# Third layer of a graph network: the sums by source node with the 0/1 matrix as weights and two float32r terms of the messages as moving data

### What is the reference?

```python
h = relu(layernorm(x))
# layers 1 and 2: mean over neighbours, two 128x128 products, relu; then x = x + result
h = relu(layernorm(x))
m_ij = relu(concat([h[src], h[dst]]) @ W_interact + b_interact)
m_i = segment_sum(m_ij, src, 6250) / sqrt(16)
out = x + (h + relu((h + m_i) @ W_update + b_update))
```

### What does the change do?

`src_hot` becomes the weights of `source_sum` and the message the moving data. The message is held as two float32r terms side by side: ScalarE's relu writes the first (`msg[..., 0, :]`), and a new VectorE operation writes the second, what relu of the sum in PSUM has beyond the first (`low_term`). The 256 columns of a tile give a block's sum with a node to a partition, in two halves. VectorE adds the halves (`whole_sum`), TensorE turns the result (`turn_sum`), and `keep_sum` adds that. The factor 0.25 moves from the message to `src_hot`, whose tiles have 126 columns in place of 125. Some semaphores that are used once are merged into one.

```diff
-                a.activation(src_hot[gi % 6], far, ACT.Relu, scale=-1.0, bias=one_c[:, 0:1]).then_inc(e_srchot, 1)
+                a.activation(src_hot[gi % 6], far, ACT.Relu, scale=-0.25, bias=quarter[:, 0:1]).then_inc(e_srchot, 1)
...
-                a.activation(msg[:, gi % 3, :], ps[:, gi % 4, 0:GW], ACT.Relu, scale=0.25).then_inc(e_msg, 1)
+                a.activation(msg[gi % 3][:, :, 0, :], ps[:, gi % 4, 0:GW].rearrange("p (j f) -> p j f", j=GT), ACT.Relu
+                             ).then_inc(e_msg, 1)
...
             def edge_sum(gi):
                 b, g = divmod(gi, GB)
                 pe.wait_ge(e_rowhot, gi + 1)
                 if gi > 3:
-                    pe.wait_ge(e_msg, gi - 3)
+                    pe.wait_ge(e_low, gi - 3)
...
             def source_sum(gi):
                 b, g = divmod(gi, GB)
-                pe.wait_ge(e_msg, gi + 1)
+                pe.wait_ge(e_low, gi + 1)
                 pe.wait_ge(e_srchot, gi + 1)
                 if g == 0 and b > 1:
-                    pe.wait_ge(e_added, b - 1)
+                    pe.wait_ge(e_whole, 2 * (b - 1))
                 for j in range(GT):
-                    last = t.matmul(ps[:, 4 + b % 2, 0:BN], msg[:, gi % 3, j * P:(j + 1) * P], src_hot[gi % 6][:, j, :],
+                    last = t.matmul(ps[0:BE, 4 + b % 2, 0:2 * D], src_hot[gi % 6][:, j, :],
+                                    msg[gi % 3][:, j, :, :].rearrange("p k f -> p (k f)"),
                                     start=g == 0 and j == 0, stop=g == GB - 1 and j == GT - 1)
                 last.then_inc(e_psum, 1)
+
+            def turn_sum(b):
+                pe.wait_ge(e_whole, 2 * b + 2)
+                if b:
+                    pe.wait_ge(e_added, b)
+                t.transpose(ps[:, 7, 2 * P:2 * P + BN], block_sum[0:BN, :], ident[0:BN, 0:BN]).then_inc(e_turned, 1)
...
                 edge_sum(gi)
+                if g == 4 and b:
+                    turn_sum(b - 1)
...
+            def low_term(gi):
+                dve.wait_ge(e_msg, gi + 1)
+                if gi > 2:
+                    dve.wait_ge(e_psum, gi - 2)
+                v.scalar_tensor_tensor(out=msg[gi % 3][:, :, 1, :],
+                                       in0=ps[:, gi % 4, 0:GW].rearrange("p (j f) -> p j f", j=GT), scalar=0.0,
+                                       in1=msg[gi % 3][:, :, 0, :].bitcast(f32), op0=ALU.max, op1=ALU.subtract
+                                       ).then_inc(e_low, 1)
+
+            def whole_sum(b):
+                dve.wait_ge(e_psum, (b + 1) * GB)
+                if b:
+                    dve.wait_ge(e_turned, b)
+                v.tensor_copy(block_sum[0:BN, :], ps[0:BN, 4 + b % 2, 0:D]).then_inc(e_whole, 1)
+                dve.wait_ge(e_whole, 2 * b + 1)
+                v.tensor_tensor(out=block_sum[0:BN, :], in0=block_sum[0:BN, :], in1=ps[0:BN, 4 + b % 2, D:2 * D],
+                                op=ALU.add).then_inc(e_whole, 1)
+
             def keep_sum(b):
-                dve.wait_ge(e_psum, (b + 1) * GB)
+                dve.wait_ge(e_turned, b + 1)
                 to = hT[:, b * BN:(b + 1) * BN]
-                v.tensor_tensor(out=to, in0=to, in1=ps[:, 4 + b % 2, 0:BN], op=ALU.add).then_inc(e_added, 1)
+                v.tensor_tensor(out=to, in0=to, in1=ps[:, 7, 2 * P:2 * P + BN], op=ALU.add).then_inc(e_added, 1)
...
                 add_rows(gi)
+                if gi:
+                    low_term(gi - 1)
                 if gi + AHEAD < NGR:
                     prepare(gi + AHEAD)
                 if g == AHEAD and b:
+                    whole_sum(b - 1)
+                if g == AHEAD + 1 and b:
                     keep_sum(b - 1)
```

More of the change, by code:

```diff
@@ L10, in gnn_kernel @@
     f16 = mybir.dt.float16
+    f32r = mybir.dt.float32r
     bf16 = mybir.dt.bfloat16
@@ L66, in gnn_kernel @@
     NB = N // BN
+    BE = BN + 1
     TB = 18
@@ L145, in gnn_kernel, with over @@
     with ctx:
+        start = {}
         def sb(name, shape, dt=f32):
+            start[name] = -(-nc.sbuf_base // 32) * 32
             return ctx.enter_context(nc.sbuf_tensor(name, shape, dt))
+        def over(name, of, byte, shape):
+            return nc.alloc_sbuf_tensor_at(name, shape, f32r, offset=start[of] + byte)
         def sem(name):
@@ L190, in gnn_kernel @@
         down_c = sb("down_c", [P, 12])
-        one_c = sb("one_c", [P, 1])
+        quarter = sb("quarter", [P, 1])
         g_node = sb("g_node", [P, 2], i32)
@@ L286, in gnn_kernel @@
         assert o + 4 * MW * P <= HI * SC
-        msg_f = slab_f[0][:, NT * D:NT * D + 3 * GW]
-        assert NT * D + 3 * GW <= HI * SC // 2
-        msg = msg_f.rearrange("p (s n) -> p s n", s=3)
+        assert NT * D + 2 * GW <= HI * SC // 2 and (KU * FH + 2 * GW) * 4 + 24 <= 4 * 3 * KW // 2
+        assert 4 * (NB * D + 6 * GW) <= NT * TERMS * P * 2
+        msg = [over(f"msg_{of}", of, byte, [P, GT, 2, D]) for of, byte in (
+            ("slab0", 4 * NT * D), ("work", -(-4 * KU * FH // 32) * 32), ("table", 4 * (NB * D + 4 * GW)))]
         row_lane = hot_b[:, 0:2 * CAP].rearrange("p (s n) -> p s n", s=2)
@@ L302, in gnn_kernel @@
         brest = tslot[:, :, :].rearrange("p s (t f) -> p s t f", f=D)
-        src_hot = [x[:, :, :].rearrange("p s n -> p (s n)")[:, k * GT * BN:(k + 1) * GT * BN].rearrange(
-            "p (j n) -> p j n", j=GT) for x in (tslot, rest) for k in range(3)]
+        src_hot_r = [over(f"src_hot_{of}", of, 0, [P, 3, GT * BE]) for of in ("tslot", "rest")]
+        src_hot = [x[:, k, :].rearrange("p (j n) -> p j n", j=GT) for x in src_hot_r for k in range(3)]
         l_f = iota_b[:, :].bitcast(f32)
@@ L314, in gnn_kernel @@
         g_hot = scaled[:, D:D + BN]
+        block_sum = scaled[:, 0:D]
         s_const = sem("s_const")
@@ L322, in gnn_kernel @@
         s_diag = sem("s_diag")
-        s_et = sem("s_et")
+        s_once = sem("s_once")
         k_flag = sem("k_flag")
-        k_sum = sem("k_sum")
         s_rounds = sem("s_rounds")
@@ L334, in gnn_kernel @@
         k_placed = sem("k_placed")
+        ONCE_EDGES, ONCE_FLAGS, ONCE_BLOCKS, ONCE_ENDS = 1, 2, 3, 4
         def norm_sems(k):
@@ L361, in gnn_kernel @@
         q_build = sem("q_build")
-        q_need = sem("q_need")
-        q_ends = sem("q_ends")
         q_rows = sem("q_rows")
-        q_vsum = sem("q_vsum")
         q_gate = sem("q_gate")
@@ L414, in gnn_kernel @@
         e_msg = sem("e_msg")
+        e_low = sem("e_low")
+        e_whole = sem("e_whole")
+        e_turned = sem("e_turned")
         e_psum = sem("e_psum")
@@ L690, in _ @@
             numbers(up_c[:, :], [[BN, 12]], 1)
-            p.memset(one_c[:, :], 1.0).then_inc(s_iota, 1)
+            p.memset(quarter[:, :], 0.25).then_inc(s_iota, 1)
             p.iota(down_c[:, :], pattern=[[BN, 12]], base=BN - 1, channel_multiplier=-1,
@@ L1000, in source_hot @@
                     act.wait_ge(e_psum, gi - 5)
-                far = lnw[:, :, :].rearrange("p k t -> p (k t)")[:, 0:GT * BN].rearrange("p (j n) -> p j n", j=GT)
+                far = lnw[:, :, :].rearrange("p k t -> p (k t)")[:, 0:GT * BE].rearrange("p (j n) -> p j n", j=GT)
                 if gi:
@@ L1004, in source_hot @@
                 for j in range(GT):
-                    last = a.activation(far[:, j, :], iota_w[:, 0:BN], ACT.Square,
+                    last = a.activation(far[:, j, :], iota_w[:, 0:BE], ACT.Square,
                                         bias=lane_g[:, gi * GT + j:gi * GT + j + 1])
@@ L1037, in _ @@
                 last = t.matmul(ps[:, 4, h * HG:(h + 1) * HG], ones[0:HG, :], diag[:, h, :], start=True, stop=True)
-            last.then_inc(s_et, 1)
+            last.then_inc(s_once, 1)
             def norm_transpose(S, c):
@@ L1063, in _ @@
             pe.wait_ge(k_flag, 2)
-            t.matmul(ps[:, 7, 0:1], ones[:, :], flag[:, 2:3], start=True, stop=True).then_inc(k_sum, 1)
+            t.matmul(ps[:, 7, 0:1], ones[:, :], flag[:, 2:3], start=True, stop=True).then_inc(s_once, 1)
             pe.wait_ge(s_w, 16 * 11)
@@ L1170, in spread_histogram @@
                 t.matmul(ps[:, 7, 0:HH * TH * HL - half], ones[0:TH * HH, :], flat[:, half:HH * TH * HL],
-                         start=True, stop=True).then_inc(q_need, 1)
+                         start=True, stop=True).then_inc(s_once, 1)
             def first_layer():
@@ L1216, in second_layer @@
                             t.matmul(ps[:, 7, 0:1], ones[:, :], gate[:, 0:1], start=True, stop=True
-                                     ).then_inc(q_vsum, 1)
+                                     ).then_inc(s_once, 1)
                         if s == NS - 1 and u in (11, 14):
@@ L1318, in _ @@
             source_sum(NGR - 1)
+            turn_sum(NB - 1)
             update(NC - 1)
@@ L1357, in _ @@
                 tile_stats(x0, t)
-            dve.wait_ge(s_et, 1)
+            dve.wait_ge(s_once, ONCE_EDGES)
             for h in range(2):
@@ L1454, in _ @@
                                         op0=ALU.mult, op1=ALU.add))
```

(13 more changed lines are left out.)

### What did one profiled run look like?

The page is one execution under the profiler, slowest core; times in us unless marked ns, Lnnn a source line. Parts: engine busy times, 40 slices in busy tenths (PEclk is TensorE's granted clock), DMA queues, the critical chain, the costliest instruction groups (busy, mean ns, idle before and its releaser), DMA issues.

```text
span 1885.1 us, 45388 instructions
## 1 busy us (share of the span) xinstructions
PE 1694.0 (90%) x16778; PEld 1472.1 (78%) x16778; DVE 1432.5 (76%) x5527; ACT 1037.5 (55%) x2015; POOL 1024.9 (54%) x1075
## 2 busy tenths in 40 slices
PE   1606798999999979999999759999999999999998
PEld 1403676888778757777777649999999999999998
DVE  7968998999998335676653558888787777887776
ACT  1715575666667450000000248877777777777776
POOL 3364105656551004566551157777777777777775
PEclk9955999999999999999999879999999999999998
DMA  3005526465553656666666223443443444444442
GB/s 99 1 1 169 211 114 217 151 220 192 178 218 116 255 188 253 238 244 240 239 240 227 59 72 104 104 111 107 123 114 104 112 111 105 111 107 122 115 105 71
DMA packets 135014, 276.48 MB, mean 147 GB/s; under 512 B 21160, under 2 KB 82393, under 8 KB 134794
## 3 DMA queue, kind: packets, MB, share of 16 engines
q1 hardware_dynamic: 98427, 201.82, 31.1%
q0 software_dynamic: 34784, 71.17, 14.2%
q10 hardware_dynamic: 1584, 0.59, 0.1%
HBM read 192.26 MB, written 84.45 MB: 147 GB/s over the span
## 4 chain that ended last, share of the span: by engine, by line
PE 45%; DVE 24%; POOL 16%; issue 8%; DMA 4%; ACT 1%; POOLq 1%; SPq 1%; DVEq 0%
PE ps L1111 23%; POOL cells L810 8%; DVE hot L1595 7%; PE ps L1284 6%; PE ps L1277 5%; PE ps L1295 4%; POOL cell_lo L810 3%; POOL cell_hi L810 3%; DVE hot L1589 3%; PE ps L1097 2%; PE ps L1144 2%; DMA cells<-b_rows,work 2%; DVE keys L1685 1%; DVE keys L1619 1%; DVE keys L1684 1%
## 5 line engine op out<-in xcount | busy, mean ns | idle before, releaser
L1111 PE MATMUL ps<-slab,table 128*128 128x320 bf16 x4704 | 688.0, 300 | 2.5 <-DVE table L1834 2.4
L1111 PEld LDWEIGHTS ps<-slab,table 128*128 128x128 bf16 x4704 | 460.8, 98 | 167.9 <-DVE table L1834 2.9
L900 ACT ACTIVATE slab<-ps 128x980 bf16<-128x980 f32 x256 | 322.4, 1274 | 193.7 <-PE ps L1097 193.6
L810 POOL DMA_INDIRECT cells<-b_rows,work x336 | 319.9, 952 | 102.3 <-issue 96.9
L1284 PE MATMUL ps<-slab 125*128 125x128 bf16 x5496 | 357.1, 219 | 0.2 <-DVE slab L1917 0.2
L1284 PEld LDWEIGHTS ps<-slab 125*128 125x128 bf16 x5496 | 333.3, 98 | 4.8 <-DVE slab L1917 0.8
L1277 PE MATMUL ps<-table 125*128 125x128 f32 x1800 | 317.2, 286 | 1.7 <-DVE table L1911 1.7
L1005 ACT ACTIVATE lnw<-iota_w,keys 128x125 f32<-128x125 f32 x900 | 289.8, 389 | 1.6 <-POOL slab L801 1.6
L1277 PEld LDWEIGHTS ps<-table 125*128 125x128 f32 x1800 | 250.0, 192 | 1.9 <-issue 1.9
L1019 ACT ACTIVATE slab<-ps 128x384 f32<-128x384 f32 x300 | 146.1, 487 | 170.7 <-DVE ps L1926 167.6
L770 POOL DMA_INDIRECT hot<-t_rows,pairs x160 | 168.7, 1054 | 120.0 <-PE ps L1144 77.0
(11 more groups left out here) (304 smaller groups left out, 2144.6 us busy)
## 6 DMA issues: line engine op xcount, KB each, us to landing
slabs_d<-slab SPq DMA_DIRECT2D x16, 3920.0 KB, 12.9
slab<-slabs_d SPq DMA_DIRECT2D x16, 3920.0 KB, 14.4
hot<-lane_d SPq DMA_DIRECT2D x50, 576.0 KB
t_rows<-table SPq DMA_DIRECT2D x2, 4800.0 KB, 17.7
cells<-b_rows,work POOLq DMA_INDIRECT x336
inv<-inv_row SPq DMA_DIRECT2D x32, 160.0 KB
keys<-up_d SPq DMA_DIRECT2D x50, 96.0 KB
keys<-down_d SPq DMA_DIRECT2D x50, 96.0 KB
```

The source lines that it names most:

```text
L810: p.indirect_dma_start(rows_g[gi % RS][:, j, :], None, b_rows, bass.IndirectOffsetOnAxis(ap=node_t[:, t:t + 1], axis=0)).then_inc(e_gath[g ...
L900: a.activation(slab[par][:, :, u * UB * BW:(u + 1) * UB * BW].rearrange("p h (k d) -> p k h d", k=UB), psum_unit(u).rearrange("p k (h d) - ...
L1111: last = t.matmul(ps[:, 4 + par, 0:width], table[:, k // TERMS, k % TERMS, :], slab[par][:, k // TERMS, 0:width], start=k == 0, stop=k == ...
```

### How fast was the old version?

| What | Before |
|---|---|
| median time of three runs | 1886.67 us |
| span of the profiled execution | 1885.1 us |
| TensorE busy over the span | 1694.0 us (90%) |
| VectorE busy | 1432.5 us (76%) |
| ScalarE busy | 1037.5 us (55%) |
| GpSimd busy | 1024.9 us (54%) |
| `source_sum`'s matmul (L1295) with the matrix in `tslot` | 900 instructions, mean 275 ns |

### Faster or slower?

Run time went up by 0.73%.

The kernel after the change took 1899.86 us, the median of four runs (1898.45 to 1901.44 us), against 1885.78 us before (four runs, 1884.5 to 1888.29 us). The ratio is 1.0073, with a 95% interval of 1.0059 to 1.0088: slower by 14 us.

A forecast was written before the change was run, and what follows sets the result against it. The prediction took the gathers' 2.5 us a group as the bound before, and VectorE at 2.56 us after; 300 groups at 0.06 us more are 18 us, and the end loses about 1 us less what the products save: 1905 us, range 1885 to 1932.

The forecast's parts named there:

- the row gathers set the end: Third layer: GpSimd's two gathers a group, one each 1.25 us, make 2.5 us and set the end; TensorE is only level.
- The products would take half of TensorE's time in the source sum: TensorE, third layer: three float32 products a group fall from 0.67 us to some 0.35 us, so 2.15 us a group.
- The low term and the block's sum would put VectorE over the gathers: VectorE, third layer: 1.96 us plus 0.48 us low term plus 0.09 us block's sum is 2.53 us, over 2.5 us.
- The slowdown a group: Third layer: VectorE at 2.56 us with small waits, 0.06 us more in each of 300 groups, 18 us.
- The strongest case for faster: Third layer: VectorE's 41 us of waits reflect TensorE's pace; freed, 2.45 us a group, about 1872 us; chance of faster 0.10.
- What the sum took for granted: VectorE's work a group in the third layer, added from separate operation times: 1.96 + 0.48 + 0.09 = 2.53 us.

### Why was the prediction right?

The prediction was that the change makes the kernel slower, 1905 us with a range of 1885 to 1932 us; the time was 1899.86 us, 14 us over before (ratio 1.0073, 1.0059 to 1.0088). The main cause is the work that the change gives VectorE, above all the new operation for the low term, about 0.54 us in each of 300 groups (0.46 us to the start of the next operation). Before the change VectorE was idle 0.51 us a group, and the low term and the block's sum together use that up: with the low term left out for all but three groups, and the products, the turn of a block and its sum as the change has them, the kernel took 1887.36 us, the time of before (1886.35 us on the same chip). The low term without the block's sum was not run.

**TensorE looked like the limit, but the row gathers set the end.** Right. TensorE was busy all 50 us of a stretch, and so near the gathers' pace that the two couldn't be told apart by busy time. What told them apart were GpSimd's gathers at an even 1.25 us, two to a group, and VectorE's 41 us in 200 of waiting for rows to land. With two thirds of the source products taken out of the kernel before, it took 1886.26 us against 1886.35 us. TensorE did hold VectorE back in the first half of the stage (34.2 us of waits for it up to 1500 us, then next to none), but GpSimd went on issuing into the ring meanwhile, so that this cost no time at the end. The Trainium skill's page "Perfetto Trace Analysis", section "Identifying the Most-Contended Engine", warns that TensorE's matmul busy share is no good measure of how near it is to its roofline, and advises the share of its weight loads. The trace agrees: with products of 0.44 us in 2.5 us removed, 18%, the matmul share from 1500 to 1700 us fell from 99% to 88% and that of the weight loads from 98% to 84%. But neither share told what set the end, for at 98% of weight loads TensorE was not it.

**The products would take half of TensorE's time in the source sum.** Right: 0.67 us a group became 0.36 us, against 0.35 us predicted. It gave nothing, because the gathers' 2.5 us a group stood above it. With one gather a group and no low term, the changed kernel took 1808.75 us, against 1872.74 us for the kernel before with one gather: 64 us were there to be had, and two other limits kept them.

**The low term and the block's sum would put VectorE over the gathers.** Right, with sizes near. The low term took 0.54 us for the 0.57 us that were interpolated between operations of 256 and 640 columns, and 0.46 us for 0.48 us net of overlap. The Trainium skill's page "VectorE: DVE Perf Modes", in its section on the TRN2 errata, gives 120 cycles and one a column for a source in PSUM; by that, (120 + 384) / 0.96 GHz is an estimate of 525 ns, and the rows have 540 to 546 ns. VectorE was busy 49.86 us of 50 in one stretch and 47.66 in the next, where it had been busy 39 to 41 us, and its 41 us in 200 of waits for transfers were gone.

**The slowdown a group was put too high.** Predicted were 18 us, from VectorE at 2.56 us a group against the gathers' 2.5 us, plus a little at the end; measured were 14 us. From the first addition of gathered rows to the last the profiled runs had 2.529 us a group after the change and 2.484 us before, 0.045 us more in place of 0.06 us. Both terms were too high. VectorE's operations were put at 2.53 us and its waits at 0.03 us; it was busy 736.87 us of the 754 us from 1128 to 1882 us, about 2.47 us a group, and idle 0.06 us. Before the change a group took less than the gathers' 2.5 us, because the first gather starts 16 us ahead of the first addition and the last only 2.5 us ahead of the last. At the end, the path from the last addition of gathered rows on took 10.6 us in place of 10.2 us. GpSimd was hardly held back: its last gather began only 1.9 us later, and 11 us of the loss came after it, as VectorE worked off groups whose rows already lay in the ring.

**The strongest case for faster was that VectorE's waits reflected TensorE's pace.** The case was that a freed TensorE would shorten these waits, and with them the time. It did not hold: with two thirds of the source products left out of the kernel before, VectorE still waited 38.7 us in 200 for transfers and the time stayed.

**What the sum took for granted and shouldn't have.** It took the length of VectorE's operations as independent of the gathers. With one gather a group the changed kernel took 1877.24 us, 22.6 us less, though VectorE was full in both and I had expected it to stay within some 5 us of 1900 us. So VectorE is the limit, but part of what fills it is the gathers' effect on it, about 0.06 us a group, which is more than the 0.045 us a group that the change lost. With one gather VectorE's pace was 2.466 us a group, under the 2.484 us of the kernel before; by these two numbers, as an estimate, the change would have lost nothing if the gathers didn't lengthen VectorE's operations.

### What carries over to other kernels?

When two engines run at nearly the same pace, the busy share doesn't say which of them sets the end; look for the engine that never waits, at an even spacing, and for who waits for it, and count the work of each a round before moving work between them. A cheaper product bought with a new operation on a third engine is worth nothing while another limit stands as high as the product did, and a loss as soon as that third engine's sum passes the limit: here VectorE went from 1.97 us of work a group to 2.47 us, and to 2.53 us with its waits, against the gathers' 2.5 us. A deep ring hides an engine that is slightly too slow until the last transfer has landed, so look for its cost at the end of the stage. Where two paces lie within some hundredths of a microsecond, an operation's length has to be taken beside the traffic that it will run beside.

### What did the runs show of the hardware that was not expected?

VectorE's operations took longer while GpSimd issued two gathers a group. In the changed kernel `prepare`'s operation of 256 columns took 381 ns on average with two gathers and 346 ns with one, and the addition of the gathered rows to PSUM 452 and 424 ns, while the low term didn't lengthen (544 and 546 ns). Within one run, VectorE's round for a group with seven end matrices took 2.50 us while gathers were issued and 2.39 us past the last one. The gathers themselves kept their 1.25 us, even with VectorE full.

The trace of the changed kernel shows when it happens. An operation of 256 columns that started 0.6 to 0.7 us after the start of a gather, and so ran over the end of the gather's 0.95 us on GpSimd, took 428 ns on average (108 cases); the other 188 took 346 ns. With rows landing but no gather ending within it, it took 344 ns, so what lengthens it is the end of GpSimd's own work on a gather and not the transfer of the rows. The low term took 542 ns wherever it fell. The addition lengthens only behind other work of VectorE: in the kernel before, additions that started 0.6 to 0.9 us after a gather's start took 433 ns, and none more, when VectorE had been idle before them (37 cases), and 522 ns right behind another operation (29 cases). So it is the `tensor_scalar` operation ahead of it that is held up.

The Trainium skill's page "SBUF — State Buffer", section "Who interferes with whom", says that VectorE and GpSimd share a port pair, that `tensor_scalar` can take it in its two-port modes, and that the loser is fully blocked. The trace agrees in that it is `tensor_scalar` that lengthens beside gathers; it differs in the size, as the operations of 256 columns took at most 0.12 us more than undisturbed, and in a single case 0.23 us (576 ns), and not the 0.94 us more of a gather's whole record. That the shared port is the reason fits these rows but was not tested apart.
